# Residual sum as an identity product on TensorE, layer-norm statistics on ScalarE, transposed tokens loaded one slot earlier: an attention and mixture-of-experts kernel on one core

## The chip, the core and the metric

The kernel runs on one core of one Trainium2 chip. A core has TensorE (PE; its weight loads are listed as PEld), VectorE (DVE), ScalarE (ACT), GpSimd (POOL) and SyncE (SP), each with an instruction queue of its own that is worked in order; they meet only at semaphores. The metric is the device time of one execution in microseconds (us). Before the change the median of three runs is 789.91 us (789.37 to 792.03).

## The reference, cut to what matters

4096 tokens of 256 numbers, as 32 tiles of 128. Layer one: attention among the 16 heads of one token (not among tokens), output projection, residual, layer norm. Layer two: a mixture of eight experts, two for each token, residual, layer norm.

```python
q = x @ Wq + bq;  kv = (x @ Wdown + bdown) @ Wup + bup      # q, k, v: 16 heads of 16, rotary on q and k
att = softmax(einsum('bthd,btgd->bthg', q, k) / sqrt(16))    # 16 x 16 scores in each token
out = einsum('bthg,btgd->bthd', att, v) @ Wout + bout
x1 = layernorm(x + out)                                      # (r - mean) / sqrt(var + 1e-5)
gate = softmax(x1 @ Wg.T); top two experts, weights renormalised
x2 = layernorm(x1 + sum over experts of weight * ((a * sigmoid(b)) @ Wo + bo)),  a, b = split(x1 @ W1[e].T + b1[e])
```

## The kernel before, in words

There are three stages: attention, norm and routing, tile by tile (the first 443 us or so); the experts' hidden layer in 71 blocks of 128 rows; and a late stage of 32 tiles that gathers, projects and norms. The change touches the first stage alone.

The first stage is a software pipeline of slots. In slot s each engine does its part for a different tile; `tile_of(m, j, lag, steady)` gives tile s - lag - 2, with s = 8m + j. Every engine's code has one function `slot(m, j, steady)`, and the order of the text in it is the order of its queue. The steps of one tile, with the lag in brackets:

- SP loads the transposed tokens `xt` [-2] into one of four buffers when kv of four tiles before is done (L391 to L394), and the tokens `xtok` [0] when the residual of four tiles before is done (L386 to L390). It stores x1 [4], waits for that store to land (L395 to L400), and in every fourth slot loads a megabyte of expert weights (L405).
- TensorE: latent [-2] (L499), q and k, v [-1] (L508 to L514), scores [1] (L480: the sum over 16 head dimensions, as 16 fp32 products of the identity with the products that GpSimd has formed), transposes of the normalised attention output [3] (L490), output projection y [3] (L525, L526; eight more columns, D to D + E, carry the router's logits). In its queue, scores come first, then transposes, latent, q, kv, y, and in every fourth slot the count products of the routing (L531 to L538).
- GpSimd: the products q times k [0] (L755, `sprod`), the power that makes rstd [4] (L765), two pieces of the weights' low halves in half of the slots (L769), and two indirect DMAs that scatter x1 to the experts' rows (L784).
- VectorE: softmax's maximum and difference [1] (L964 smax, L974 sdiff), sum, weighted values and their reduction [2] (L933 zsum, L941 vprod, L995 osum, L1017 onorm), and the norm's part [4]: residual (L886), router sum (L890), bn_stats (L903), bn_aggr (L918), variance plus epsilon (L924 veps). In every fourth slot, from slot 10 on, it also routes a group of four tiles; its 29 small instructions are written between the others.
- ScalarE: exponential of the router (L620), copies of ot (L628), latent (L634), q, lx, kv (L649 to L656), the exponential (L642), and the norm's application x1 [4] (L668 to L674: negated mean, shift, result), and every fourth slot a cast of weights (L679).

The residual's lines on VectorE, and the product into whose sum the tokens could go, on TensorE:

```python
dve.wait_ge(y_ready, t4 + 1)
dve.tensor_tensor(res[:, b4], ps_y[:, 0:D], xtok[:, jt4 % GT], ALU.add).then_inc(ln_step, 1)
dve.tensor_tensor(lraw[:, jt4], ps_y[:, D:D + E], lx[:, jt4], ALU.add).then_inc(lraw_ready, 1)

pe.matmul(ps_y[:, 0:D + E], ot[:, c], wout[:, c], start=(c == 0), stop=False)
mm = pe.matmul(ps_y[:, 0:D + E], ones_b[:], by_split[:], start=False, stop=True)
```

`ps_y` is one PSUM bank without a second buffer: y of a tile waits until `lraw_ready` of the tile before, which stands behind the residual on VectorE. `ln_step` counts four steps for each tile.

Of the kernel before, what the change touches and what calls it, by code (L numbers as in the profile page):

```python
# [22 lines left out]
ALU = mybir.AluOpType  # L23
# [3 lines left out]
P = 128  # L27
# [41 lines left out]
def postln_kernel(nc, d, out):  # L69

    with ExitStack() as ctx:
# [6 lines left out]
        def sem(name):  # L78
            return ctx.enter_context(nc.semaphore(name))
# [34 lines left out]
        def sb1(name, shape, dt=F32):  # L114
            return stage1.enter_context(nc.sbuf_tensor(name, shape, dt))
# [15 lines left out]
        onorm = sb1("onorm", [P, 2, D])  # L131
        ot = sb1("ot", [P, NC, P])
        res = sb1("res", [P, 2, D])
        stats = sb1("stats", [P, 6])
        mv = sb1("mv", [P, 2, 2])
        veps = sb1("veps", [P, 2])
        neg_mean = sb1("neg_mean", [P, 1])
        mean_shift = sb1("mean_shift", [P, U])
        mhalf = sb1("mhalf", [P, 1])
        rstd = sb1("rstd", [P, U])  # L140
# [114 lines left out]
        ot_ready, ot_copied = sem("ot_ready"), sem("ot_copied")  # L255
        y_ready, ln_step = sem("y_ready"), sem("ln_step")
        rstd_ready, x1_ready = sem("rstd_ready"), sem("x1_ready")
        lat_ones, count_consts, consts_in = sem("lat_ones"), sem("count_consts"), sem("consts_in")
        x1_stored = sem("x1_stored")
        lx_copied, lraw_ready = sem("lx_copied"), sem("lraw_ready")  # L260
# [68 lines left out]
        def rounds(m, j, lag):  # L329

            return m * 2 + (j - lag - 2) // GT + 1
# [40 lines left out]
        def _(sp):  # L372
# [12 lines left out]
            def slot(m, j, steady):  # L385
                t, jt, live, past = tile_of(m, j, 0, steady)  # L386
                if live:
                    if past(GT):
                        sp.wait_ge(ln_step, LN * (t - GT) + 1)
                    sp.dma_start(xtok[:, jt % GT], d["x"][t]).then_inc(x_in[jt % GT], 16)  # L390
                t, jt, live, past = tile_of(m, j, -2, steady)  # L391
                if live and past(GT):
                    sp.wait_ge(kv_ready, t - GT + 1)
                    sp.dma_start(xt[:, jt % GT], d["xT"][t]).then_inc(xt_in[jt % GT], 16)  # L394
                t, jt, live, past = tile_of(m, j, 4, steady)  # L395
                if live:
                    sp.wait_ge(x1_ready, t + 1)
                    sp.dma_start(x1_dram[t], x1[:, jt]).then_inc(x1_stored, 16)
                    sp.wait_ge(x1_stored, 16 * (t + 1))
                    after_waits(sp)  # L400
                if j % GT == 1 and (steady or m * 2 + j // GT < E):
                    g = m * 2 + j // GT
                    if steady or g > 0:
                        sp.wait_ge(w1_lo_done, W1C * g)
                    sp.dma_start(w1_raw[:], d["w1"][g]).then_inc(w1_in, 16)  # L405

                if not steady and m == 0 and j == GT:
                    for name, buf in (("wo", wo), ("bo", bo), ("iota_p", iota_p)):
                        sp.dma_start(buf[:], d[name]).then_inc(w2_in, 16)
                    sp.wait_ge(zeros_set, 1)  # L410
                    for k in range(NB - USED):
                        sp.dma_start(routed_x[ZROW + k * BR:ZROW + (k + 1) * BR], zeros[:]).then_inc(tails_zeroed, 16)
# [35 lines left out]
        def _(pe):  # L448
# [20 lines left out]
            def slot(m, j, steady):  # L469
# [47 lines left out]
                if live:  # L517
                    if not past(1):
                        pe.wait_ge(gate_set, 1)
                        pe.wait_ge(bias_step, 2 * SPLIT)  # L520
                    pe.wait_ge(ot_copied, t + 1)
                    if past(1):
                        pe.wait_ge(lraw_ready, t)
                    for c in range(NC):
                        pe.matmul(ps_y[:, 0:D + E], ot[:, c], wout[:, c], start=(c == 0), stop=False)  # L525
                    mm = pe.matmul(ps_y[:, 0:D + E], ones_b[:], by_split[:], start=False, stop=True)  # L526
                    mm.then_inc(y_ready, 1)

# [77 lines left out]
        def _(act):  # L606
            act.dma_start(xt[:, 0], d["xT"][0]).then_inc(xt_in[0], 16)
            act.dma_start(wq[:], d["wq"]).then_inc(wq_in, 16)
            act.wait_ge(w_in, 16 * WEIGHT_LOADS)

            def slot(m, j, steady):
                if m == T // U and j == 4:
                    act.wait_ge(scores_ready, T)
                    for e in range(E):
                        act.dma_start(b1[:, e], d["b1"][e]).then_inc(b1_in, 16)

                q, k, live, past = group_of(m, j, steady)
                if live:
# [40 lines left out]
                if live:  # L659
                    act.wait_ge(rstd_ready, t + 1)  # L660
                    if past(1):
                        act.wait_ge(x1_ready, t)
                    if past(U):
                        act.wait_ge(scattered[jt % GT], 16 * TOPK * (rounds(m, j, 4) - 2))
                        act.wait_ge(x1_stored, 16 * (t - U + 1))
                        act.wait_ge(route_step, ROUTE * (m * 2 + (j - 6) // GT - 1))
                    inverse = rstd[:, jt:jt + 1]
                    act.activation(neg_mean[:], mv[:, jt % 2, 0:1], ACT.Copy, scale=-1.0).then_inc(shift_step, 1)  # L668
                    act.wait_ge(shift_step, 2 * t + 1)
                    act.activation(mean_shift[:, jt:jt + 1], neg_mean[:], ACT.Copy, scale=inverse).then_inc(shift_step, 1)  # L670
                    act.wait_ge(shift_step, 2 * t + 2)

                    act.activation(x1[:, jt], res[:, jt % 2], ACT.Identity, bias=mean_shift[:, jt:jt + 1],
                                   scale=inverse).then_inc(x1_ready, 1)  # L674
# [56 lines left out]
        def _(pool):  # L731
# [2 lines left out]
            pool.dma_start(ones[:], d["ones"]).then_inc(ones_in, 16)  # L734
            pool.memset(mhalf[:], -0.5).then_inc(const_set, 1)
            pool.wait_ge(const_set, 1)
            pool.memset(lat[LAT:LAT + 1], 1.0).then_inc(lat_ones, 1)
            pool.wait_ge(lat_ones, 1)
            pool.wait_ge(before_in, 16)
# [94 lines left out]
        def _(dve):  # L834
# [24 lines left out]
            def slot(m, j, steady):  # L859
# [16 lines left out]
                at = ROUTE * q  # L876
                of_group = slice(k * GT, (k + 1) * GT)

                if live4:
                    dve.wait_ge(y_ready, t4 + 1)  # L880
                    dve.wait_ge(x_in[jt4 % GT], 16 * rounds(m, j, 4))
                    if past4(2):
                        dve.wait_ge(x1_ready, t4 - 1)
                    if past4(1):
                        dve.wait_ge(ln_step, LN * t4)
                    dve.tensor_tensor(res[:, b4], ps_y[:, 0:D], xtok[:, jt4 % GT], ALU.add).then_inc(ln_step, 1)  # L886
                    dve.wait_ge(lx_copied, t4 + 1)
                    if past4(U):
                        dve.wait_ge(route_step, ROUTE * (m * 2 + (j - 6) // GT - 1))
                    dve.tensor_tensor(lraw[:, jt4], ps_y[:, D:D + E], lx[:, jt4], ALU.add).then_inc(lraw_ready, 1)  # L890
                if routed:

                    dve.wait_ge(x1_ready, GT * (q + 1))
# [4 lines left out]
                    dve.tensor_tensor(lshift[:], wg_sum.rearrange("p (o e) -> p o e", o=1).broadcast_to([P, GT, E]),  # L898
                                      mean_shift[:, of_group].rearrange("p (t o) -> p t o", o=1).broadcast_to([P, GT, E]),
                                      ALU.mult).then_inc(route_step, 1)  # L900
                if live4:
                    dve.wait_ge(ln_step, LN * t4 + 1)
                    dve.bn_stats(stats[:], res[:, b4]).then_inc(ln_step, 1)  # L903
                if routed:
                    dve.wait_ge(route_step, at + 2)
                    dve.tensor_tensor(logits[:], lscaled, lshift[:], ALU.add).then_inc(route_step, 1)
# [3 lines left out]
                    dve.tensor_tensor(gdiff[:], logits[:], gmax.rearrange("p (t o) -> p t o", o=1).broadcast_to([P, GT, E]),  # L910
                                      ALU.subtract).then_inc(route_step, 1)

                if live4:
                    dve.wait_ge(ln_step, LN * t4 + 2)
                    if past4(2):
                        dve.wait_ge(rstd_ready, t4 - 1)
                    after_waits(dve)
                    dve.bn_aggr(mv[:, b4], stats[:]).then_inc(ln_step, 1)  # L918
                if routed:
                    dve.wait_ge(gexp_ready, q + 1)  # L920
                    dve.tensor_reduce(gz[:], gexp[:], AX.X, ALU.add).then_inc(route_step, 1)
                if live4:
                    dve.wait_ge(ln_step, LN * t4 + 3)
                    dve.tensor_scalar(veps[:, b4:b4 + 1], mv[:, b4, 1:2], LN_EPS, None, ALU.add).then_inc(ln_step, 1)  # L924
                if routed:
                    dve.wait_ge(route_step, at + 6)
                    dve.reciprocal(gzinv, gz[:]).then_inc(route_step, 1)
# [1 line left out]
                if live2:  # L929
                    dve.wait_ge(exp_ready, t2 + 1)  # L930
                    if past2(1):
                        dve.wait_ge(norm_step, NORM * t2)
                    dve.tensor_reduce(zsum[:], ps_p[:, 0:HG].rearrange("p (h g) -> p h g", h=H), AX.X,  # L933
                                      ALU.add).then_inc(norm_step, 1)
                if routed:
                    dve.wait_ge(route_step, at + 7)
                    dve.tensor_tensor(score[:], gexp[:], gzinv.rearrange("p (t o) -> p t o", o=1).broadcast_to([P, GT, E]),
                                      ALU.mult).then_inc(route_step, 1)
# [255 lines left out]
```

## Time and profile before

| what | value |
|---|---|
| median of three runs | 789.91 us |
| the profiled execution | 789.36 us |
| its span, first to last instruction | 787.0 us |
| mean granted TensorE clock | 0.937 of full speed |
| busy, TensorE | 651.6 us (83%) |
| busy, VectorE | 626.9 us (80%) |
| busy, GpSimd | 472.0 us (60%) |
| busy, ScalarE | 256.7 us (33%) |

How to read it: the shares are means over three stages with different limits, so a change to one stage is read from that stage's stretches and timeline, not from these totals. Busy time of TensorE counts pipelined products that overlap, and so overstates it. A row of a timeline gives start (us), duration (us), engine, line, operation, output and inputs, shape, count, and in brackets the engine's idle time before it with what ended it.

### The profile page before, as it was taken

The page shows a single profiled execution, that of the slowest core. Times are in us where ns is not written, and L with a number is a line of the kernel's source. Part 1 is how long each engine was busy: PE and PEld are TensorE (multiplying, and loading weights), DVE is VectorE, ACT ScalarE, POOL GpSimd, SP SyncE. Part 2 cuts the span into 40 slices and gives each one's busy share as a digit, 9 for nine tenths or more (in the row PEclk, how much of TensorE's full clock was granted, in tenths as well). Part 3 has the DMA queues.
Part 4 walks back from the last instruction along what each step waited for, and adds up shares of the span by engine and source line. Part 5 has one row for each costly group of instructions (what it writes and reads, how often), then busy time and mean ns, then how long its engine had stood idle before and what let it go on. Part 6 is the DMA issues. An engine that isn't in the chain of part 4 may idle for free.

```text
span 787.0 us, 11984 instructions
## 1 busy us (share of the span) xinstructions
PE 651.6 (83%) x3252; PEld 457.2 (58%) x3252; DVE 626.9 (80%) x1129; ACT 256.7 (33%) x585; POOL 472.0 (60%) x322
## 2 busy tenths in 40 slices
PE   4999989899899798998862149999999999477874
PEld 3787777767677576776741125555545554365753
DVE  1499999999999999999999527777777777376875
ACT  3013132232312222222211225555555554243341
POOL 4887769979799797998941622222222221677771
PEclk9899999999999999999995569999999999699998
DMA  8010121311312222112115524344334433678783
GB/s 263 23 67 28 34 81 47 116 53 54 107 48 76 78 68 101 53 55 101 47 41 183 198 72 141 136 141 142 138 131 141 141 138 119 205 222 272 236 252 108
DMA packets 58332, 91.71 MB, mean 117 GB/s; under 512 B 7997, under 2 KB 40509, under 8 KB 57246
## 3 DMA queue, kind: packets, MB, share of 16 engines
q1 hardware_dynamic: 43774, 56.34, 21.4%
q0 software_dynamic: 8256, 25.31, 10.2%
q10 hardware_dynamic: 6240, 9.32, 3.4%
q8 instruction: 29, 0.48, 0.3%
q14 instruction: 33, 0.27, 0.1%
HBM read 53.58 MB, written 37.36 MB: 116 GB/s over the span
## 4 chain that ended last, share of the span: by engine, by line
PE 29%; issue 28%; DVE 27%; POOL 12%; DMA 2%; ACT 1%; DVEq 0%; POOLq 0%; SPq 0%; ACTq 0%
DVE ps_o L995 16%; POOL sprod L821 7%; PE ps_kv L575 4%; PE ps_t L575 4%; PE ps_q L575 4%; PE ps_s L575 4%; PE ps_p L575 4%; PE ps_y L575 4%; PE ps_o L561 2%; PE ps_s L480 2%; DVE zsum L933 1%; POOL sprod L755 1%; DVE res L886 1%; POOL routed_x L784 1%; DVE stats L903 1%
## 5 line engine op out<-in xcount | busy, mean ns | idle before, releaser
L755 POOL TENSOR_TENSOR sprod<-qt,kv 128x4096 f32<-128x4096 f32 x32 | 229.1, 7161 | 57.2 <-ACT qt L649 43.3
L480 PE MATMUL ps_s<-sprod,eye 128*128 128x256 f32 x1024 | 230.8, 384 | 17.6 <-DVE sdiff L974 13.4
L480 PEld LDWEIGHTS ps_s<-sprod,eye 128*128 128x128 f32 x1024 | 193.7, 192 | 52.3 <-issue 22.7
L799 POOL TENSOR_TENSOR w_raw<-xrow,w_raw 128x256 bf16<-128x256 f32 x71 | 47.6, 670 | 159.2 <-ACT w_raw L701 159.2
L995 DVE TENSOR_REDUCE ps_o<-vprod 128x256 f32<-128x4096 f32 x32 | 141.3, 4416 | 0.0
L941 DVE TENSOR_TENSOR vprod<-ps_p,kv 128x4096 f32<-128x4096 f32 x32 | 141.2, 4414 | 0.0
L821 POOL DMA_INDIRECT sprod<-routed_g,pick x64 | 64.7, 1011 | 23.6 <-issue 16.7
L784 POOL DMA_INDIRECT routed_x<-x,posi x64 | 64.3, 1005 | 18.7 <-issue 15.2
L628 ACT COPY ot<-ps_t 128x256 f32<-128x256 f32 x32 | 11.9, 372 | 179.7 <-PE ps_t L499 113.7
L1110 DVE SCALAR_TENSOR_TENSOR w_raw<-sprod,comb 128x512 f32<-128x512 f32 x32 | 24.0, 751 | 32.0 <-ACT sprod L715 32.0
L499 PE MATMUL ps_t<-xt,wdown 128*128 128x128 f32 x128 | 23.9, 312 | 28.2 <-DMA xt<-in_xT_dram 19.6
L715 ACT ACTIVATE sprod<-sprod,comb 128x512 f32<-128x512 f32 x32 | 23.1, 722 | 64.5 <-DMA sprod<-routed_g,pick 64.5
L695 ACT COPY xts<-ps_o 128x512 bf16<-128x512 bf16 x71 | 41.5, 585 | 6.5 <-PE ps_o L561 3.1
L561 PEld LDWEIGHTS ps_o<-eye_b,w_raw 128*128 128x128 bf16 x284 | 21.9, 99 | 31.2 <-issue 13.2
L561 PE MATMUL ps_o<-eye_b,w_raw 128*128 128x128 bf16 x284 | 27.8, 221 | 14.4 <-POOL w_raw L799 14.4
L499 PEld LDWEIGHTS ps_t<-xt,wdown 128*128 128x128 f32 x128 | 18.2, 203 | 35.0 <-DMA xt<-in_xT_dram 26.0
L525 PE MATMUL ps_y<-wout,ot 128*128 128x264 f32 x128 | 36.9, 412 | 1.8 <-ACT ot L628 1.8
L642 ACT ACTIVATE ps_p<-sdiff 128x256 f32<-128x256 f32 x32 | 12.4, 388 | 79.2 <-DVE sdiff L974 79.0
L525 PEld LDWEIGHTS ps_y<-wout,ot 128*128 128x128 f32 x128 | 25.9, 205 | 20.8 <-issue 15.0
L508 PE MATMUL ps_q<-wq,xt 128*128 128x264 f32 x128 | 37.3, 418 | 0.0
L769 POOL TENSOR_TENSOR w_lo<-w_raw,w_hi 128x512 bf16<-128x512 f32 x32 | 36.3, 1152 | 0.0
L514 PE MATMUL ps_kv<-wup,lat 65*128 65x512 f32 x64 | 35.4, 636 | 0.0
(178 smaller groups left out, 1155.7 us busy)
## 6 DMA issues: line engine op xcount, KB each, us to landing
routed_g<-vprod SPq DMA_DIRECT2D x71, 256.0 KB, 2.0
xrow<-routed_x SPq DMA_DIRECT2D x71, 128.0 KB, 2.0
w_raw<-in_w_dram SPq DMA_DIRECT2D x8, 1024.0 KB, 4.8
xtok<-in_x_dram SPq DMA_DIRECT2D x32, 128.0 KB, 2.1
x_dram<-x SPq DMA_DIRECT2D x32, 128.0 KB, 1.7
sprod<-in_b_dram ACTq DMA_DIRECT2D x8, 512.0 KB, 7.7
x<-x_dram SPq DMA_DIRECT2D x32, 128.0 KB, 3.4
out_dram<-vprod ACTq DMA_DIRECT2D x8, 512.0 KB, 4.7
```

Of the source, the lines that this page charges most:

```text
L480: mm = pe.matmul(ps_s[:, 0:HG], eye[:], sprod[:, b, k], start=(k == 0), stop=(k == DH - 1))
L499: mm = pe.matmul(ps_lat, wdown[:, c], xt[:, jt % GT, c], start=(c == 0), stop=(c == NC - 1))
L525: pe.matmul(ps_y[:, 0:D + E], ot[:, c], wout[:, c], start=(c == 0), stop=False)
L561: tr = pe.transpose(ps_xt[:, at:at + P], xsplit[:, jb, s, c * P:(c + 1) * P], eye_b[:])
L575: mm = pe.matmul(hidden_bank[jb][half][:], xts[:, jb, x, kc], w[:, bass.ds(e, 1), at:at + HID].rearrange("p o n -> p (o n)"), start=(n == ...
L695: act.copy(xts[:, jb].rearrange("p s c n -> p (s c n)"), ps_xt[:, 0:2 * NC * BR]).then_inc(xt_copied, 1)
L755: pool.tensor_tensor(sprod[:, b].rearrange("p d (h g) -> p d h g", h=H), qr, kr, ALU.mult).then_inc(sprod_ready, 1)
L784: pool.indirect_dma_start(routed_x, bass.IndirectOffsetOnAxis(ap=posi[:, k, n, s:s + 1], axis=0), x1[:, k * GT + n], None).then_inc(scatte ...
L799: pool.tensor_tensor(xsplit[:, jb, 1], xrow[:, jb], xsplit[:, jb, 0], ALU.subtract).then_inc(x_lo_done, 1)
L821: pool.indirect_dma_start(yg[:, jt, s], None, routed_g, bass.IndirectOffsetOnAxis(ap=pick[:, k, n, s:s + 1], axis=0)).then_inc(gathered[jt ...
L941: dve.tensor_tensor(vprod[:].rearrange("p (h d) g -> p h d g", h=H), ps_p[:, 0:HG].rearrange("p (h o g) -> p h o g", h=H, o=1).broadcast_t ...
L995: dve.tensor_reduce(osum, vprod[:], AX.X, ALU.add).then_inc(norm_step, 1)
```

## The change

TensorE adds the tokens to the output projection by a product with the identity, so that `ps_y` holds the residual sum. ScalarE copies it to `res` and sums it along the row in the same instruction, forms the negated mean, squares the centred row with a sum, and scales that to variance plus epsilon. VectorE keeps only the router sum of the norm's part, behind zsum instead of at the head of the slot. SP loads `xt` with lag -3 instead of -2, and `xtok` waits for TensorE's y instead of VectorE's residual. The constant epsilon is set once by GpSimd.

```diff
@@ SP
-                        sp.wait_ge(ln_step, LN * (t - GT) + 1)
+                        sp.wait_ge(y_ready, t - GT + 1)
                     sp.dma_start(xtok[:, jt % GT], d["x"][t]).then_inc(x_in[jt % GT], 16)
-                t, jt, live, past = tile_of(m, j, -2, steady)
+                t, jt, live, past = tile_of(m, j, -3, steady)
                 if live and past(GT):
                     sp.wait_ge(kv_ready, t - GT + 1)
@@ TensorE
                         pe.wait_ge(lraw_ready, t)
+                        pe.wait_ge(ln_step, LN * (t - 1) + 1)
                     for c in range(NC):
                         pe.matmul(ps_y[:, 0:D + E], ot[:, c], wout[:, c], start=(c == 0), stop=False)
+                    pe.wait_ge(x_in[jt % GT], 16 * rounds(m, j, 3))
+                    pe.matmul(ps_y[:, 0:D], eye[:], xtok[:, jt % GT], start=False, stop=False)
                     mm = pe.matmul(ps_y[:, 0:D + E], ones_b[:], by_split[:], start=False, stop=True)
@@ ScalarE, at the head of the slot, ahead of the router's exponential
+                t, jt, live, past = tile_of(m, j, 4, steady)
+                if live:
+                    b = jt % 2
+                    act.wait_ge(y_ready, t + 1)
+                    if past(1):
+                        act.wait_ge(ln_step, LN * t)
+                    if past(2):
+                        act.wait_ge(x1_ready, t - 1)
+                    act.activation(res[:, b], ps_y[:, 0:D], ACT.Copy, accum_out=xsum[:]).then_inc(ln_step, 1)
+                    act.wait_ge(ln_step, LN * t + 1)
+                    act.activation(neg_mean[:, b:b + 1], xsum[:], ACT.Copy, scale=-1.0 / D).then_inc(ln_step, 1)
+                    act.wait_ge(ln_step, LN * t + 2)
+                    act.activation(junk[:], res[:, b], ACT.Square, bias=neg_mean[:, b:b + 1], accum_out=sqsum[:]).then_inc(ln_step, 1)
+                    act.wait_ge(ln_step, LN * t + 3)
+                    if past(2):
+                        act.wait_ge(rstd_ready, t - 1)
+                    act.activation(veps[:, b:b + 1], sqsum[:], ACT.Identity, bias=eps[:], scale=1.0 / D).then_inc(ln_step, 1)
@@ ScalarE, x1
-                    act.activation(neg_mean[:], mv[:, jt % 2, 0:1], ACT.Copy, scale=-1.0).then_inc(shift_step, 1)
-                    act.wait_ge(shift_step, 2 * t + 1)
-                    act.activation(mean_shift[:, jt:jt + 1], neg_mean[:], ACT.Copy, scale=inverse).then_inc(shift_step, 1)
-                    act.wait_ge(shift_step, 2 * t + 2)
+                    act.activation(mean_shift[:, jt:jt + 1], neg_mean[:, jt % 2:jt % 2 + 1], ACT.Copy, scale=inverse).then_inc(shift_step, 1)
+                    act.wait_ge(shift_step, t + 1)
@@ VectorE, head of the slot
-                if live4:
-                    dve.wait_ge(y_ready, t4 + 1)
-                    dve.wait_ge(x_in[jt4 % GT], 16 * rounds(m, j, 4))
...
-                    dve.tensor_tensor(res[:, b4], ps_y[:, 0:D], xtok[:, jt4 % GT], ALU.add).then_inc(ln_step, 1)
...
-                    dve.tensor_tensor(lraw[:, jt4], ps_y[:, D:D + E], lx[:, jt4], ALU.add).then_inc(lraw_ready, 1)
...
-                    dve.bn_stats(stats[:], res[:, b4]).then_inc(ln_step, 1)
...
-                    dve.bn_aggr(mv[:, b4], stats[:]).then_inc(ln_step, 1)
...
-                    dve.tensor_scalar(veps[:, b4:b4 + 1], mv[:, b4, 1:2], LN_EPS, None, ALU.add).then_inc(ln_step, 1)
@@ VectorE, behind zsum
+                if live4:
+                    dve.wait_ge(y_ready, t4 + 1)
+                    dve.wait_ge(ln_step, LN * t4 + 1)
+                    dve.wait_ge(lx_copied, t4 + 1)
+                    if past4(U):
+                        dve.wait_ge(route_step, ROUTE * (m * 2 + (j - 6) // GT - 1))
+                    dve.tensor_tensor(lraw[:, jt4], ps_y[:, D:D + E], lx[:, jt4], ALU.add).then_inc(lraw_ready, 1)
```

## Rows read from the trace of the kernel before

**Rows 1.** Stretches of four tiles: length, busy per engine, clock, DMA share.

```profile
203.48:253.73 50.25, 44.15 (x215) 34.97 (x215) 49.09 (x85) 13.47 (x38) 43.29 (x21) 1.00 0.22 74
303.98:354.20 50.22, 45.62 (x215) 36.03 (x215) 49.06 (x85) 13.47 (x38) 43.24 (x21) 0.97 0.22 74
```

The columns are TensorE, its weight loads, VectorE, ScalarE, GpSimd (us, instructions), granted clock, DMA share, GB/s.

**Rows 2.** VectorE's timeline, one plain slot.

```profile
230.33 0.41 DVE L886 TENSOR_TENSOR res<-ps_y,xtok 128x256 f32<-128x256 f32 x1
230.66 0.16 DVE L890 TENSOR_TENSOR ps_o<-ps_y,lx 128x8 f32<-128x8 f32 x1
230.78 0.43 DVE L903 BATCH_NORM_STATS2 stats<-res 128x6 f32<-128x256 f32 x1
...
231.67 0.42 DVE L933 TENSOR_REDUCE zsum<-ps_p 128x16 f32<-128x256 f32 x1
...
236.90 0.42 DVE L974 TENSOR_TENSOR sdiff<-ps_s,smax 128x256 f32<-128x256 f32 x1
...
241.69 0.42 DVE L1017 TENSOR_TENSOR onorm<-ps_o,zinv 128x256 f32<-128x256 f32 x1
242.03 0.41 DVE L886 TENSOR_TENSOR res<-ps_y,xtok 128x256 f32<-128x256 f32 x1
```

**Rows 3.** VectorE's timeline in the start-up, before the first statistics.

```profile
45.32 0.42 DVE L1017 TENSOR_TENSOR onorm<-ps_o,zinv 128x256 f32<-128x256 f32 x1
45.84 0.43 DVE L933 TENSOR_REDUCE zsum<-ps_p 128x16 f32<-128x256 f32 x1
```

**Rows 4.** VectorE's timeline, a routed slot, and the last group's routing.

```profile
203.48 0.41 DVE L886 TENSOR_TENSOR res<-ps_y,xtok 128x256 f32<-128x256 f32 x1
...
205.55 0.19 DVE L927 RECIPROCAL ps_o<-gz 128x4 f32<-128x4 f32 x1
205.65 0.41 DVE L933 TENSOR_REDUCE zsum<-ps_p 128x16 f32<-128x256 f32 x1
...
437.76 0.20 DVE L895 TENSOR_TENSOR ps_o<-ps_o,rstd 128x32 f32<-128x32 f32 x1 [1.88 <-ACT x L673]
...
439.24 0.18 DVE L927 RECIPROCAL ps_o<-gz 128x4 f32<-128x4 f32 x1
```

**Rows 5.** TensorE's timeline: a slot without waits, and a later slot's scores.

```profile
52.62 7.07 PE L480 MATMUL ps_s<-sprod,eye 128*128 128x256 f32 x32
...
62.06 1.05 PE L525 MATMUL ps_y<-wout,ot 128*128 128x264 f32 x4
62.95 0.28 PE L526 MATMUL ps_y<-by_split,ones_b 128*128 128x264 bf16 x1
...
237.47 7.14 PE L480 MATMUL ps_s<-sprod,eye 128*128 128x256 f32 x32 [0.60 <-DVE sdiff L974]
```

**Rows 6.** Waits from 45 to 440 us: total us, times, longest.

```profile
POOL sprod L755 <- ACT qt L649: 43.3, 21, 5.9
...
PE ps_t L499 <- DMA xt<-in_xT_dram: 19.6, 22, 2.2
```

**Rows 7.** GpSimd's timeline, a long and a short slot.

```profile
227.03 7.16 POOL L755 TENSOR_TENSOR sprod<-qt,kv 128x4096 f32<-128x4096 f32 x1 [0.85 <-ACT qt L649]
...
239.47 7.17 POOL L755 TENSOR_TENSOR sprod<-qt,kv 128x4096 f32<-128x4096 f32 x1
...
248.70 0.97 POOL L784 DMA_INDIRECT routed_x<-x,posi  x1 [0.30 <-issue]
```

**Rows 8.** ScalarE: timeline of a slot, and its table loads in groups by line.

```profile
238.47 0.22 ACT L668 ACTIVATE neg_mean<-mv 128x1 f32<-128x1 f32 x1
...
239.05 0.60 ACT L673 ACTIVATE x<-res,mean_shift,rstd 128x256 f32<-128x256 f32 x1
245.87 0.37 ACT L628 COPY ot<-ps_t 128x256 f32<-128x256 f32 x1 [6.22 <-PE ps_t L499]
...
L634 ACT ACT_TABLE_LOAD x1 | 1.3, 1283 | 7.6 <-PE ps_t L499 7.6
L682 ACT ACT_TABLE_LOAD x1 | 1.3, 1283 | 0.0
```

**Rows 9.** TensorE's timeline in the drain, the last tile.

```profile
432.07 2.13 PE L525 MATMUL ps_y<-wout,ot 128*128 128x264 f32 x4 [0.46 <-ACT ot L628]
433.99 0.42 PE L526 MATMUL ps_y<-by_split,ones_b 128*128 128x264 bf16 x1
```

More of the change, by code:

```diff
@@ L133, in postln_kernel @@
         res = sb1("res", [P, 2, D])
-        stats = sb1("stats", [P, 6])
-        mv = sb1("mv", [P, 2, 2])
+        junk = sb1("junk", [P, D])
+        xsum = sb1("xsum", [P, 1])
+        sqsum = sb1("sqsum", [P, 1])
+        eps = sb1("eps", [P, 1])
         veps = sb1("veps", [P, 2])
-        neg_mean = sb1("neg_mean", [P, 1])
+        neg_mean = sb1("neg_mean", [P, 2])
         mean_shift = sb1("mean_shift", [P, U])
@@ L257, in postln_kernel @@
         rstd_ready, x1_ready = sem("rstd_ready"), sem("x1_ready")
+        eps_set = sem("eps_set")
         lat_ones, count_consts, consts_in = sem("lat_ones"), sem("count_consts"), sem("consts_in")
@@ L609, in _ @@
             act.wait_ge(w_in, 16 * WEIGHT_LOADS)
+            act.wait_ge(eps_set, 1)
             def slot(m, j, steady):
@@ L736, in _ @@
             pool.wait_ge(const_set, 1)
+            pool.memset(eps[:], LN_EPS).then_inc(eps_set, 1)
+            pool.wait_ge(eps_set, 1)
             pool.memset(lat[LAT:LAT + 1], 1.0).then_inc(lat_ones, 1)
@@ L877, in slot @@
                 of_group = slice(k * GT, (k + 1) * GT)
-                if live4:
-                    dve.wait_ge(y_ready, t4 + 1)
-                    dve.wait_ge(x_in[jt4 % GT], 16 * rounds(m, j, 4))
[L882 to L885, printed above, removed]
-                    dve.tensor_tensor(res[:, b4], ps_y[:, 0:D], xtok[:, jt4 % GT], ALU.add).then_inc(ln_step, 1)
-                    dve.wait_ge(lx_copied, t4 + 1)
-                    if past4(U):
-                        dve.wait_ge(route_step, ROUTE * (m * 2 + (j - 6) // GT - 1))
-                    dve.tensor_tensor(lraw[:, jt4], ps_y[:, D:D + E], lx[:, jt4], ALU.add).then_inc(lraw_ready, 1)
                 if routed:
@@ L900, in slot @@
                                       ALU.mult).then_inc(route_step, 1)
-                if live4:
-                    dve.wait_ge(ln_step, LN * t4 + 1)
-                    dve.bn_stats(stats[:], res[:, b4]).then_inc(ln_step, 1)
                 if routed:
@@ L911, in slot @@
                                       ALU.subtract).then_inc(route_step, 1)
[L913 to L917, printed above, removed]
-                    dve.bn_aggr(mv[:, b4], stats[:]).then_inc(ln_step, 1)
                 if routed:
@@ L921, in slot @@
                     dve.tensor_reduce(gz[:], gexp[:], AX.X, ALU.add).then_inc(route_step, 1)
-                if live4:
-                    dve.wait_ge(ln_step, LN * t4 + 3)
-                    dve.tensor_scalar(veps[:, b4:b4 + 1], mv[:, b4, 1:2], LN_EPS, None, ALU.add).then_inc(ln_step, 1)
                 if routed:
```

## The prediction

> **What bounds the kernel now.** I read first the busy times by stretch, over stretches of four tiles (50.2 us each) of the attention stage [rows 1]: VectorE is busy 49.1 of 50.2 us, TensorE 44 to 46, GpSimd 43.3, ScalarE 13.5. So this stage runs at VectorE's pace, with two engines close behind. The median of the runs, 789.91 us, is 0.55 above the profiled execution (789.36; span 787.0), so a saving worked out on the trace is taken off the median.
>
> Second, VectorE's timeline. A plain slot (one tile) goes from one residual sum at 230.33 to the next at 242.03, 11.70 us, with no wait that matters [rows 2]. Every fourth slot also routes a group of four tiles; I call it the routed slot, and it takes 50.25 - 3 x 11.70 = 15.15. Third, TensorE's timeline and the waits: TensorE's scores wait for VectorE's sdiff [rows 5]; GpSimd's product waits for ScalarE's copy of q, which stands behind the exponential of that sdiff [rows 6]. Both follow VectorE, so a microsecond off VectorE is a microsecond off the slot until it overtakes one of them.
>
> **VectorE, plain slot.** Residual, bn_stats, bn_aggr and veps leave; the small router sum (L890) moves behind zsum. Before, onorm to zsum is 242.03 - 241.69 = 0.34 and then, from residual to zsum, 231.67 - 230.33 = 1.34: 1.68 in all, of which L890 is 0.12 [rows 2]. Afterwards zsum comes directly behind onorm and waits for its completion. What this costs is seen in the start-up, where no statistics stand between: 45.84 - 45.32 = 0.52 [rows 3]; a pair such as residual and bn_stats, 0.04 from end to start, would make it 0.46 [rows 2]. I take 0.52, the same two instructions. With 0.12 for L890 that is 0.64. Saved: **1.04 us**, slot 10.66.
>
> **VectorE, routed slot.** Before, the residual starts at 203.48 and zsum at 205.65, 2.17 with 0.34 of onorm ahead of it: 2.51. There the statistics partly fill waits of the routing chain, so less than their time goes. The chain without them is seen in the last group, where nothing stands between: L895 at 437.76 to the reciprocal L927 at 439.24, 1.48, and 0.10 more to zsum (205.55 to 205.65) [rows 4]. With onorm's 0.34 and L890's 0.12: 2.04. Saved: **0.47 us**.
>
> **Count.** Slots 6 to 35 hold both statistics and the large products. Seven of them are routed (10, 14, ... 34), 23 plain: 23 x 1.04 + 7 x 0.47 = **27.2 us**; a group falls from 50.25 to 50.25 - 3 x 1.04 - 0.47 = 46.66.
>
> **TensorE.** The identity product is two fp32 passes of 256 columns. Four such passes of 264 in the output projection take 62.95 - 62.06 = 0.89, so two take 0.44. A slot without waits runs from 52.62 to 63.23 at the latest (62.95 + 0.28), 10.61 [rows 5]; with the product 11.05, four times 44.2 plus the short count products. By busy times it is 44.15 + 4 x 0.44 = 45.9 [rows 1], which counts overlaps. Both lie below 46.66: hidden behind VectorE, with 0.8 to 2 us per group to spare. If that cover were gone, 0.44 per tile would show. The product's new waits are the residual copy of the tile before and the token load; behind them on PE stand the count products and the next scores. Both should be met: the token load is issued three slots ahead of its use, and the copy is costed below, under ScalarE.
>
> **Transposed tokens.** TensorE waited 19.6 us in 22 places for them, 2.2 at worst [rows 6]. Loaded one slot earlier, they have 10 us more. VectorE's pace hides these waits now, so their going is worth nothing by itself; it is TensorE's reserve. On SP's queue the token load now waits for TensorE's y instead of VectorE's residual, which came later; behind it stand the transposed load, the x1 store and the weight load, all as many as before. Cost: none.
>
> **ScalarE.** Four instructions come, at the head of its slot; neg_mean (0.22) leaves the later place. Residual copy 0.37 (the copy of ot has its shape), neg_mean 0.22, veps 0.22 [rows 8]. A square that reads a bias and sums is in no row: between 0.37 (the copy) and 0.60 (L673, same size, two pointers), I take 0.5, nearest a form with one pointer. The summing output has no row either: bounded by 0 and one more narrow instruction, 0.22, for each of two. Sum 1.3, and 0.04 for each of four dependences: 1.5, at most 2.1. ScalarE sits idle 6.22 us ahead of ot [rows 8], so this is covered. It ends x1 at 239.65 (239.4 without neg_mean), so the residual copy is done at 239.9; VectorE needs it for L890 at 241.69 + 0.52 + 0.34 = 242.55 [rows 2, 8]: 2.6 us early. TensorE's next y, some 7 us later, has it too. Behind L890 on VectorE stands vprod, so a late copy would cost VectorE its full delay.
>
> **Drain.** Behind the last tile nothing covers: TensorE is at low clock there, the projection's four passes taking 433.99 - 432.07 = 1.92 [rows 9], so the product costs 0.96. VectorE's chain from residual to veps (some 1.4 by [rows 2]) becomes ScalarE's 1.5, and neg_mean's 0.24 goes from behind it: about 0, between -0.2 and +0.5. Total **+1.0**.
>
> Forecast: 789.91 - 27.2 + 1.0 = **763.7 us**. Bounds: onorm to zsum at 0.46, 23 x 0.06 = 1.4 less; L890 at 0.2 instead of 0.12, 30 x 0.08 = 2.4 more; drain +0.5. Its own range is 762 to 767.
>
> **Rivals.** (1) **GpSimd becomes the bound.** Two of four slots take 239.47 - 227.03 = 12.44, two take 249.67 - 239.47 = 10.20 (its end is 248.70 + 0.97) [rows 7]: 45.3 per group without a wait, 1.4 under VectorE's 46.66. It falls behind in the long slots by up to 2 x (12.44 - 10.66) = 3.6; the product that ends at 234.19 (227.03 + 7.16) is used at 237.47 [rows 5, 7], a reserve of 3.3. Against it: the routed slot gives time back. For it: each extra 0.7 us in a GpSimd slot puts the group at 48.1; then 2.15 of 3.59 is saved, and the time is 789.9 - 27.2 x 0.60 + 1 = 774.6. Chance 0.13.
>
> (2) **A table load for each switch between Exp and Square.** The trace shows 1283 ns for a load ahead of Sigmoid, and none in the attention stage between Exp, Copy and Identity: the other stands ahead of the first activation [rows 8]. Whether Square shares their table no row tells. If not, a load stands ahead of each exponential, behind its wait. In plain slots the idle time takes it, but in the routed slot VectorE waits for gexp: 7 x 1.28, and two loads, 2.6, in the drain, +11.6: 775.3. Chance 0.06. The Trainium skill, ScalarE: Activation LUTs, section "Table sets: the hidden batching unit", says functions are loaded by named sets, with cheap ones such as copy and identity in every set; it doesn't name Square among those, and by its rule a switch for each tile is what this change risks. That the trace shows no load between Exp and Identity agrees with the page.
>
> (3) **Slower: TensorE's clock falls in the routed slot.** With transposed tokens early, TensorE reaches the count products sooner and waits there for member, the one long gap left. One group of the trace ran at a granted clock of 0.97, between the levels 1.2 and 2.4 GHz, and cost TensorE 45.62 - 44.15 = 1.5 us [rows 1]. Scores end at 244.61 (237.47 + 7.14), 4.0 ahead of the next sdiff (236.90 + 11.70 = 248.60) [rows 2, 5]; with a slot shorter by 1.04 some 3 are left, and beyond that VectorE waits. If the whole score product behind the gap ran at 1.2 GHz, 7.1 us more, VectorE would lose 4.1 per group against 3.59 gained: 7 x 0.5 + 1 above before, 794.5. Against it: the gaps of now (up to 2.2 us, then the wait for member) cost 1.5 at most, half of the cover. Chance 0.05.
>
> (4) **It doesn't free VectorE**: L890 waits for the residual copy as long as was saved. The copy would have to come 2.6 + 1.04 us late each slot; no row shows ScalarE that full. 790. Chance 0.04.
>
> **Numbers.** Forecast 0.72, rivals 0.13, 0.06, 0.05, 0.04. A measurement can tell about 0.3% (2.4 us) from no change. Faster: 0.72 + 0.13 + 0.06 = 0.91; same 0.04; slower 0.05. The range 760 to 774 takes in the forecast with its bounds and the milder half of (1) and (2), and leaves some 0.2 out.
>
> **What would show it.** Right: groups of 46.7 us in the attention stage, VectorE still busy over 97% of them, zsum directly behind onorm at 0.5, L890 without idle time, no wait of TensorE for transposed tokens, GpSimd's idle time per group down from 50.2 - 43.3 = 7 us to some 3, and the later stages as long as now. Wrong: VectorE idle ahead of smax (scores late: TensorE or GpSimd), ahead of L890 (ScalarE late) or ahead of gz (table loads), or a group over 47.5 us.

## The result, and the profile after

The median falls from 789.66 to 763.62 us (four runs each): ratio 0.9666, 95% interval 0.9645 to 0.9688, so between 24.6 and 28.0 us less. The forecast was 763.7; it starts from 789.91, the median of three of these four runs before.

Stretches of four tiles in the attention stage, after (columns as in [rows 1]):

```profile
218.42:264.94 46.52, 45.45 (x229) 37.38 (x228) 45.45 (x69) 18.56 (x58) 43.39 (x21) 1.00 0.24 80
311.46:357.98 46.52, 44.61 (x218) 36.61 (x217) 45.47 (x69) 18.52 (x58) 43.37 (x21) 0.96 0.22 77
```

A group takes 46.52 us where it took 50.25 [rows 1], and VectorE is still busy 45.45 of it, 98%. ScalarE has 5 us more, GpSimd as much as before in less time. VectorE's timeline after, two plain slots and the head of a routed one:

```profile
218.42 0.42 DVE L1025 TENSOR_TENSOR onorm<-ps_o,zinv 128x256 f32<-128x256 f32 x1
218.94 0.42 DVE L934 TENSOR_REDUCE zsum<-ps_p 128x16 f32<-128x256 f32 x1
219.28 0.17 DVE L942 TENSOR_TENSOR ps_o<-ps_y,lx 128x8 f32<-128x8 f32 x1
219.36 4.42 DVE L949 TENSOR_TENSOR vprod<-ps_p,kv 128x4096 f32<-128x4096 f32 x1
...
229.04 0.42 DVE L1025 TENSOR_TENSOR onorm<-ps_o,zinv 128x256 f32<-128x256 f32 x1
...
239.66 0.42 DVE L1025 TENSOR_TENSOR onorm<-ps_o,zinv 128x256 f32<-128x256 f32 x1
240.00 0.19 DVE L908 TENSOR_TENSOR ps_o<-ps_o,rstd 128x32 f32<-128x32 f32 x1
...
241.25 0.19 DVE L925 TENSOR_REDUCE gz<-gexp 128x4 f32<-128x32 f32 x1 [0.29 <-ACT gexp L645]
241.47 0.19 DVE L928 RECIPROCAL ps_o<-gz 128x4 f32<-128x4 f32 x1
241.56 0.41 DVE L934 TENSOR_REDUCE zsum<-ps_p 128x16 f32<-128x256 f32 x1
```

A plain slot is 229.04 - 218.42 = 10.62. zsum comes 0.52 behind onorm, as in [rows 3]; the router sum (now L942) has no idle time in front of it and takes 219.36 - 219.28 = 0.08. In the routed slot L908 to the reciprocal takes 241.47 - 240.00 = 1.47, where the last group of [rows 4] took 1.48. Of the 23 plain slots one took 10.87; what held it is not shown. ScalarE's timeline, the same slot, and the router's exponential in the routed one:

```profile
215.55 0.60 ACT L696 ACTIVATE x<-res,mean_shift,rstd 128x256 f32<-128x256 f32 x1
216.05 0.36 ACT L632 ACTIVATE res<-ps_y 128x256 f32<-128x256 f32 x1
216.32 0.19 ACT L632 ACTIVATION_READ_ACCUMULATOR res<-ps_y 128x1 f32 x1
216.54 0.20 ACT L634 ACTIVATE neg_mean<-xsum 128x1 f32<-128x1 f32 x1
216.77 0.51 ACT L636 ACTIVATE junk<-res,neg_mean 128x256 f32<-128x256 f32 x1
217.19 0.19 ACT L636 ACTIVATION_READ_ACCUMULATOR junk<-res,neg_mean 128x1 f32 x1
217.41 0.29 ACT L640 ACTIVATE veps<-sqsum,eps 128x1 f32<-128x1 f32 x1
223.19 0.37 ACT L653 COPY ot<-ps_t 128x256 f32<-128x256 f32 x1 [5.49 <-PE ps_t L502]
...
240.99 0.23 ACT L645 ACTIVATE gexp<-gdiff 128x32 f32<-128x32 f32 x1 [2.00 <-DVE gdiff L920]
```

The residual copy starts straight behind x1 of the slot before and is done at 216.4; VectorE's router sum wants it at 219.28, 2.9 later. The statistics end at 217.70, and 5.49 us of idle time are left ahead of ot. TensorE's timeline:

```profile
202.47 0.18 PE L541 MATMUL ps_r<-member,before_b 128*128 128x8 bf16 x1 [1.91 <-DVE member L995]
...
202.85 8.72 PE L483 MATMUL ps_s<-sprod,eye 128*128 128x256 f32 x32
...
215.37 7.07 PE L483 MATMUL ps_s<-sprod,eye 128*128 128x256 f32 x32
...
225.70 0.59 PE L531 MATMUL ps_y<-xtok,eye 128*128 128x256 f32 x2
226.13 0.28 PE L532 MATMUL ps_y<-by_split,ones_b 128*128 128x264 bf16 x1
226.25 7.07 PE L483 MATMUL ps_s<-sprod,eye 128*128 128x256 f32 x32
```

The product costs 226.13 - 225.70 = 0.43, and TensorE's slot 226.25 - 215.37 = 10.88, with no idle time in it. That is 0.26 more than VectorE's plain slot: TensorE falls behind in three plain slots and catches up in the routed one, where it waits for member (1.91 us in the row above). The scores behind that wait end at 202.85 + 8.72 = 211.57. VectorE's smax reads them, and here are that row and, from the kernel before, the same instruction in the slot of [rows 2]:

```profile
213.23 0.36 DVE L972 TENSOR_REDUCE smax<-ps_s 128x16 f32<-128x256 f32 x1
```

```profile
236.50 0.36 DVE L964 TENSOR_REDUCE smax<-ps_s 128x16 f32<-128x256 f32 x1
```

GpSimd's timeline:

```profile
215.71 7.18 POOL L780 TENSOR_TENSOR sprod<-qt,kv 128x4096 f32<-128x4096 f32 x1
...
228.18 7.19 POOL L780 TENSOR_TENSOR sprod<-qt,kv 128x4096 f32<-128x4096 f32 x1
...
238.41 7.17 POOL L780 TENSOR_TENSOR sprod<-qt,kv 128x4096 f32<-128x4096 f32 x1
```

12.47 for a long slot and 10.23 for a short one, as before [rows 7]. The drain, TensorE's timeline and then VectorE's:

```profile
405.51 2.13 PE L529 MATMUL ps_y<-wout,ot 128*128 128x264 f32 x4 [0.46 <-ACT ot L653]
407.43 1.06 PE L531 MATMUL ps_y<-xtok,eye 128*128 128x256 f32 x2
408.28 0.42 PE L532 MATMUL ps_y<-by_split,ones_b 128*128 128x264 bf16 x1
```

```profile
412.06 0.20 DVE L908 TENSOR_TENSOR ps_o<-ps_o,rstd 128x32 f32<-128x32 f32 x1 [2.58 <-ACT x L696]
```

Here the product costs 408.28 - 407.43 = 0.85, at a granted clock of 0.50 (1.2 GHz). From the last onorm (403.88) to L908 it is 8.18 us, where it was 437.76 - 430.44 = 7.32 [rows 4]: 0.86 more.

**The sum of the trace.** From the first tile's onorm to the last tile's (32 of them): 430.44 - 45.32 = 385.12 before, 403.88 - 47.08 = 356.80 after, 28.3 less; the drain gives 0.9 back, 27.5 in all, within the interval of the runs. The span fell by 24.1 only, because in this execution the start-up was 1.8 longer (first onorm at 47.08, not 45.32) and everything behind L908 1.6 longer.

### The profile page after: what moved, and what is told of

It reads as the page before. It is cut to its first block, busy times and chain, and to the rows that moved or that the text cites. A ratio compares the mean times of both kernels' runs of the same rounds, so it can differ in the third digit from the quotient of the medians.

```text
span 762.9 us, 12121 instructions
## 1 busy us (share of the span) xinstructions
PE 654.0 (86%) x3293; PEld 468.7 (61%) x3316; DVE 597.3 (78%) x1001; ACT 297.6 (39%) x745; POOL 473.2 (62%) x323
## 4 chain that ended last, share of the span: by engine, by line
PE 30%; issue 28%; DVE 27%; POOL 11%; DMA 1%; ACT 1%; DVEq 0%; POOLq 0%; SPq 0%; ACTq 0%
DVE ps_o L1003 18%; POOL sprod L846 7%; PE ps_kv L581 4%; PE ps_t L581 4%; PE ps_q L581 4%; PE ps_s L581 4%; PE ps_p L581 4%; PE ps_y L581 4%; PE ps_s L483 2%; PE ps_o L567 2%; DVE onorm L1025 1%; POOL routed_x L809 1%; POOL rstd L854 1%; DVE smax L972 1%; POOL sprod L780 1%
## 5 line engine op out<-in xcount | busy, mean ns | idle before, releaser
L780 POOL TENSOR_TENSOR sprod<-qt,kv 128x4096 f32<-128x4096 f32 x32 | 229.4, 7169 | 34.5 <-ACT kv L681 26.2
L483 PE MATMUL ps_s<-sprod,eye 128*128 128x256 f32 x1024 | 233.5, 387 | 4.8 <-POOL sprod L780 3.7
L483 PEld LDWEIGHTS ps_s<-sprod,eye 128*128 128x128 f32 x1024 | 196.7, 194 | 36.3 <-POOL sprod L780 4.2
L567 PEld LDWEIGHTS ps_o<-eye_b,w_raw 128*128 128x128 bf16 x284 | 21.9, 99 | 31.1 <-issue 12.8
L511 PE MATMUL ps_q<-wq,xt 128*128 128x264 f32 x128 | 34.7, 395 | 0.0
L596 PE MATMUL ps_q<-eye,w_raw 128*128 128x128 f32 x64 | 10.9, 295 | 26.7 <-DVE w_raw L1118 26.7
L972 DVE TENSOR_REDUCE smax<-ps_s 128x16 f32<-128x256 f32 x32 | 12.0, 376 | 27.8 <-PE ps_s L483 27.8
L517 PE MATMUL ps_kv<-wup,lat 65*128 65x512 f32 x64 | 33.7, 607 | 0.0
```

The costliest lines, as they stand in the source:

```text
L483: mm = pe.matmul(ps_s[:, 0:HG], eye[:], sprod[:, b, k], start=(k == 0), stop=(k == DH - 1))
L567: tr = pe.transpose(ps_xt[:, at:at + P], xsplit[:, jb, s, c * P:(c + 1) * P], eye_b[:])
L780: pool.tensor_tensor(sprod[:, b].rearrange("p d (h g) -> p d h g", h=H), qr, kr, ALU.mult).then_inc(sprod_ready, 1)
```

## The experiments

Each ratio is against runs of the kernel before that were taken beside it; their medians lie between 789.66 and 791.02.

**The parts taken apart.** First the early tokens, alone and left out:

```diff
-                t, jt, live, past = tile_of(m, j, -3, steady)
+                t, jt, live, past = tile_of(m, j, -2, steady)
```

> The changed kernel with the transposed tokens loaded as late as before. Theory (VectorE's instructions set the pace, TensorE has 1.9 us per group in reserve): the wait for the tokens comes back only where they are late, in the slot behind a weight load, and is paid from the reserve: 763.6 to 765.5. Rival (TensorE is the bound, and the early tokens made the gain): TensorE's old waits, some 2.1 us per group and more, come on top: 775 or more.

Measured: 762.76 us, ratio 0.9664 (0.9648 to 0.968). The waits of TensorE from 45 to 400 us, in this kernel:

```profile
PE ps_t L502 <- DMA xt<-in_xT_dram: 10.5, 6, 2.8
...
PE ps_r L541 <- DVE member L995: 4.0, 1, 4.0
```

Six waits of up to 2.8 us come back, in the routed slots, and take the place of the wait for member there (12.8 in 6 with the tokens early). VectorE's slots keep their 10.62 and 14.64.

And the kernel before with the opposite edit, -2 to -3:

> The kernel before with nothing but the transposed tokens one slot earlier. Theory: VectorE's pace hid those waits, so no change: 789 to 791, while TensorE's waits for the tokens (19.6 us) go to nearly 0 and turn up as waits for sdiff and member. Rival (the early tokens are a part of the gain): 770 to 785.

Measured: 790.41, ratio 1.0007 (0.999 to 1.0023). The waits of TensorE over the same stretch:

```profile
PE ps_r L535 <- DVE member L987: 20.2, 6, 3.4
PE ps_s L480 <- DVE sdiff L974: 12.2, 12, 1.5
```

The 19.6 us of [rows 6] are gone. The wait for member has grown by nearly as much (in the kernel before it was 1.9 in 2 over this stretch), that for sdiff has not (13.4 in 20). So the tokens' edit buys nothing, neither before nor after.

Then the changed kernel with the statistics on ScalarE but without the identity product; the residual and the router sum stand at the head of VectorE's slot as before, and ScalarE sums `res`:

```diff
-                    pe.matmul(ps_y[:, 0:D], eye[:], xtok[:, jt % GT], start=False, stop=False)
...
-                    act.activation(res[:, b], ps_y[:, 0:D], ACT.Copy, accum_out=xsum[:]).then_inc(ln_step, 1)
+                    act.activation(junk[:], res[:, b], ACT.Copy, accum_out=xsum[:]).then_inc(ln_step, 1)
...
+                    dve.tensor_tensor(res[:, b4], ps_y[:, 0:D], xtok[:, jt4 % GT], ALU.add).then_inc(ln_step, 1)
```

> Residual still summed on VectorE, no identity product; mean and variance on ScalarE; tokens early. Theory (sum of VectorE's instructions): a plain slot loses bn_stats, bn_aggr and veps, 0.89 us, and the router sum keeps zsum off onorm's completion, so no new wait; a routed slot loses 0.19: 23 x 0.89 + 7 x 0.19 = 21.8, drain +0.5: 768.5 (767 to 770). Rival (moving the residual is what counts, ScalarE's chain is late without it): 780 or more.

Measured: 773.95, ratio 0.9801 (0.9785 to 0.9817), 5.5 us worse than expected. Plain slots are 10.75 (the theory gives 11.70 - 0.89 = 10.81), but routed slots are 15.62 and not 14.96. ScalarE's timeline and VectorE's in a routed slot:

```profile
244.48 0.42 ACT L625 ACTIVATE junk<-res 128x256 f32<-128x256 f32 x1 [3.06 <-DVE res L904]
...
245.90 0.29 ACT L633 ACTIVATE veps<-sqsum,eps 128x1 f32<-128x1 f32 x1
246.10 0.21 ACT L638 ACTIVATE gexp<-gdiff 128x32 f32<-128x32 f32 x1
```

```profile
246.34 0.19 DVE L930 TENSOR_REDUCE gz<-gexp 128x4 f32<-128x32 f32 x1 [0.94 <-ACT gexp L638]
```

ScalarE waits 3.06 us for VectorE's residual at the head of its slot. The router's exponential stands behind the four statistics in the same queue, and VectorE waits for it. To see whether this order is the cause, the next kernel has the exponential ahead of the statistics:

```diff
+                q, k, live, past = group_of(m, j, steady)
+                if live:
+                    act.wait_ge(route_step, ROUTE * q + 5)
+                    act.activation(gexp[:], gdiff[:], ACT.Exp).then_inc(gexp_ready, 1)
                 t, jt, live, past = tile_of(m, j, 4, steady)
...
-                q, k, live, past = group_of(m, j, steady)
-                if live:
-                    act.wait_ge(route_step, ROUTE * q + 5)
-                    act.activation(gexp[:], gdiff[:], ACT.Exp).then_inc(gexp_ready, 1)
```

> The statistics alone, as in the run that came out at 774 instead of 768.5, with the router's exponential placed ahead of the statistics in ScalarE's queue. Theory: there the exponential stood behind statistics that could start only with VectorE's residual, and VectorE waited 0.94 instead of 0.29 us for it in each routed slot; now routed slots go from 15.6 to 14.95 and 7 x 0.65 = 4.6 come back: 769.4 (768.5 to 771). Rival (the miss lies elsewhere, in the drain or in TensorE): 773 to 775.

Measured: 768.46, ratio 0.9715 (0.9698 to 0.9733). Routed slots are 14.97, and the row on VectorE's timeline reads:

```profile
243.42 0.19 DVE L930 TENSOR_REDUCE gz<-gexp 128x4 f32<-128x32 f32 x1 [0.30 <-ACT gexp L624]
```

So that was the miss. In the whole change the order does no harm: the residual sum lies ready in `ps_y` a slot earlier, ScalarE is done with the statistics early, and its exponential waits 2.00 us for VectorE's gdiff (row at 240.99). Last, the kernel before with the product and the early tokens but without the statistics; ScalarE only copies `ps_y` to `res`:

```diff
+                    pe.matmul(ps_y[:, 0:D], eye[:], xtok[:, jt % GT], start=False, stop=False)
...
+                    act.copy(res[:, jt % 2], ps_y[:, 0:D]).then_inc(ln_step, 1)
...
-                    dve.tensor_tensor(res[:, b4], ps_y[:, 0:D], xtok[:, jt4 % GT], ALU.add).then_inc(ln_step, 1)
```

> Identity product on TensorE, ScalarE copies the residual sum, statistics still on VectorE; tokens early. Theory: VectorE loses the residual alone, 0.33 us in each of 30 slots, 9.9; drain +1.0: 780.8 (779.5 to 782.5). Together with the statistics alone that is 31.7 us saved on VectorE, more than the whole change's 28.3 in its trace, because the whole change lays zsum directly behind onorm and pays its completion, 0.18 in 23 slots. Rival (TensorE's product costs what it saves): 788 or more.

Measured: 780.82, ratio 0.9889 (0.9872 to 0.9905). Plain slots 11.32, routed 14.83. By plain slot the two parts save 11.70 - 10.75 = 0.95 and 11.70 - 11.32 = 0.38, together 1.33; the whole change saves 1.08. Of the difference, 0.25, 0.18 is that zsum waits behind onorm (0.52 instead of 0.34), and some 0.05 that the router sum is cheaper without the residual or bn_stats beside it (0.07 instead of 0.12 in both runs), which both parts count.

**How far the other engines are.** Products of a tile of zeros, one or three more for each tile, on TensorE; they leave the sum as it is:

```diff
+                    for _ in range(1):
+                        pe.matmul(ps_y[:, 0:D], eye[:], zeros[:], start=False, stop=False)
```

> The changed kernel with one more identity product for each tile (of a tile of zeros, so the sum stays). Theory: 0.44 us per slot makes TensorE's group 4 x 11.32 + 0.4 = 45.7 us, still under VectorE's 46.5, so only the drain pays, 0.85: 764.5 (763.5 to 766). Rival (TensorE already sets the pace): 30 x 0.44 more, 776 or more.

> The same with three more products. Theory: TensorE's slot is 12.20 us, its group 49.2, 2.7 over VectorE's, and TensorE becomes the bound: 7 x 2.7 and some for the slots outside, drain 2.6: 786 (781 to 791). Rival (TensorE has much more in reserve than its timeline shows): under 770.

Measured: 765.33 us with one, ratio 0.9693 (0.9669 to 0.9716); 785.63 with three, ratio 0.9943 (0.9924 to 0.9962). With one, VectorE's slots stay at 10.62 and 14.64, but for two at 11.31 ahead of the first routed slot, where five plain slots follow each other and TensorE's 10.88 + 0.43 shows. With three, a group runs 10.61, 11.45, 12.17, 14.88 (onorm to onorm on VectorE), 49.1, and its waits show

```profile
DVE smax L975 <- PE ps_s L484: 16.0, 15, 1.4
```

12.17 is TensorE's 10.88 and three times 0.43: TensorE is the bound then, by the sum of its start-to-start times.

GpSimd, with one or two more powers of one column in each slot:

```diff
+                    pool.tensor_tensor(pjunk[:], veps[:, b:b + 1], mhalf[:], ALU.pow).then_inc(pool_extra, 1)
```

> The changed kernel with one more small power on GpSimd in each slot, some 0.55 to 0.65 us. Theory: GpSimd's group goes from 45.3 to 47.5 to 47.9 us, 1.0 to 1.4 over VectorE's 46.5, and GpSimd becomes the bound: 763.6 + 7 x 1.0 to 1.4, 769 to 774, with VectorE waiting for scores. Rival 1 (GpSimd is the bound already): 7 x 2.2 to 2.6 more, 780 or more. Rival 2 (GpSimd far from the bound): 763.6.

> The changed kernel with two extra powers on GpSimd in each slot instead of one. Theory: GpSimd's lag adds up from group to group and costs nothing until it has used up a reserve of some 3.5 us (with one extra, 0.9 per group, the first longer slot was the fourth routed one). Two extras make its group 49.6, 3.1 over VectorE's; the reserve is gone after the first group and the rest is paid in full: 763.6 + 7 x 3.1 - 3.5 = 781.8 (778 to 785). Rival (no reserve; one extra costs some 0.07 per slot): twice the first cost, 768.

Measured: 765.7 with one, ratio 0.9691 (0.9669 to 0.9712); 779.44 with two, ratio 0.9849 (0.9831 to 0.9867). One extra cost 2.1 and not the 5 to 10 expected. The routed slots in their order, onorm to onorm, are with one extra 14.64, 14.63, 14.63, 15.17, 15.32, 15.53, 15.87; with two 14.64, 15.31, 18.05, 18.05, 17.80, 18.06, 17.85. Plain slots stay as they were. GpSimd falls behind by a fixed amount in each group, 0.9 us with one extra, and waits on other engines that cost nothing take this up first. TensorE's timeline with one extra, late in the stage, in two slots next to each other:

```profile
366.14 7.17 PE L485 MATMUL ps_s<-sprod,eye 128*128 128x256 f32 x32 [0.76 <-POOL sprod L783]
...
379.10 10.04 PE L485 MATMUL ps_s<-sprod,eye 128*128 128x256 f32 x32 [3.41 <-POOL sprod L783]
```

So the scores come late, but VectorE waits for them in the last routed slot only (0.66 and 0.76 in the two runs). The other routed slots become longer by GpSimd's lag in two other ways: rstd, which stands behind the product in its queue, comes late, and one small instruction of VectorE lasts longer. With two extras, ScalarE's row and VectorE's in the slot of 17.80 that starts at 293.71:

```profile
294.77 0.30 ACT L696 ACTIVATE mean_shift<-neg_mean,rstd 128x1 f32<-128x1 f32 x1 [3.74 <-POOL rstd L793]
```

```profile
295.73 0.20 DVE L916 TENSOR_TENSOR ps_o<-ps_o,rstd 128x32 f32<-128x32 f32 x1 [1.60 <-ACT x L699]
...
297.40 0.19 DVE L933 TENSOR_REDUCE gz<-gexp 128x4 f32<-128x32 f32 x1 [0.71 <-ACT gexp L648]
...
304.40 1.22 DVE L997 TENSOR_SCALAR vsum_eps<-vsum 128x4 f32<-128x4 f32 x1
```

ScalarE waits for rstd, x1 comes late, and the routing's first instruction starts 2.02 behind onorm instead of 0.34. The router's exponential, behind x1 and the statistics on ScalarE, costs 0.41 more. The rest is vsum_eps, 1.22 instead of 0.16: it ends at 305.62, as GpSimd's product does (298.42 + 7.17 = 305.59). Together 3.15 of the 3.16 by which this slot is longer than 14.64. With one extra, ScalarE's wait for rstd grows from group to group, 0.39, 1.27, 2.16, until the first longer slot, 15.17; there vsum_eps takes 0.58, 0.42 of the 0.53 lost. With two extras a late group takes 10.61 + 10.62 + 10.62 + 18.05 = 49.9, and GpSimd's product four slots apart (259.90 and 309.80) 49.9 as well (49.6 was expected): the full rate, once those waits are used up.

**A faster order.** In plain slots zsum moves behind vprod and zinv between smax and sdiff, so that neither zsum nor sdiff stands directly behind the instruction whose result it waits for:

```diff
-                if live2:
-                    dve.wait_ge(exp_ready, t2 + 1)
...
                     dve.tensor_tensor(lraw[:, jt4], ps_y[:, D:D + E], lx[:, jt4], ALU.add).then_inc(lraw_ready, 1)
...
                        ALU.mult).then_inc(vprod_ready, 1)
+                if not routed:
+                    if live2:
+                        dve.tensor_reduce(zsum[:], ps_p[:, 0:HG].rearrange("p (h g) -> p h g", h=H), AX.X,
+                                          ALU.add).then_inc(norm_step, 1)
```

> The changed kernel with another order on VectorE in plain slots: router sum, vprod, zsum, smax, zinv, sdiff, so that neither zsum waits for onorm nor smax's result is waited for with nothing between. Theory: 0.20 to 0.22 us less in each of 23 slots, group 45.9, still above GpSimd's 45.3 and TensorE's 44: 758.8 (758 to 760.5). Rival (GpSimd is the bound already at 46.5): no gain, 763.6.

Measured: 758.8, ratio 0.9607 (0.9588 to 0.9627): faster than both kernels, the intervals of the two ratios lying apart. VectorE's timeline, a plain slot:

```profile
216.23 0.42 DVE L1041 TENSOR_TENSOR onorm<-ps_o,zinv 128x256 f32<-128x256 f32 x1
216.57 0.16 DVE L943 TENSOR_TENSOR ps_o<-ps_y,lx 128x8 f32<-128x8 f32 x1
216.64 4.41 DVE L953 TENSOR_TENSOR vprod<-ps_p,kv 128x4096 f32<-128x4096 f32 x1
220.97 0.41 DVE L963 TENSOR_REDUCE zsum<-ps_p 128x16 f32<-128x256 f32 x1
221.31 0.41 DVE L984 TENSOR_REDUCE smax<-ps_s 128x16 f32<-128x256 f32 x1
221.64 0.24 DVE L989 RECIPROCAL zinv<-zsum 128x16 f32<-128x16 f32 x1
221.80 0.38 DVE L998 TENSOR_TENSOR sdiff<-ps_s,smax 128x256 f32<-128x256 f32 x1
...
226.55 0.42 DVE L1041 TENSOR_TENSOR onorm<-ps_o,zinv 128x256 f32<-128x256 f32 x1
```

10.32 instead of 10.62, more than the 0.22 expected: onorm is followed at once (0.34), and the steps from vprod to osum close up too. The group is 45.57 now, 0.3 above GpSimd's 45.3; by these times a further cut on VectorE would meet GpSimd, which was not tried.

## Why the prediction was right

- **The bound.** VectorE's own instructions set the slot before and after; it is busy 98% of a group, and neither TensorE, GpSimd nor ScalarE ends a wait of it in the steady stage, but for gexp in each routed slot, 0.29, which is part of the 1.47 (0.15 before, where bn_aggr stood in front of it). Shown by the slots and by the runs that slow TensorE or GpSimd a little and cost 1.7 and 2.1 us. GpSimd's idle time per group is 46.52 - 43.39 = 3.1, the 3 that was named as a sign.
- **VectorE, plain slot.** 1.04 was forecast, 1.08 measured. onorm to zsum came out at the 0.52 taken from the start-up; the term that was off is the router sum: 0.12 had been carried over from its old place, and it takes 0.08 in the new one. In [rows 2] bn_stats stood behind it and started 0.04 after the residual's end (230.74 to 230.78), so part of the 0.12 was a wait for the residual. Over 30 slots that is 1.2, and 27.2 + 1.1 is the 28.3 measured.
- **VectorE, routed slot.** 0.47 forecast; 15.15 - 14.63 = 0.52 measured, 0.05 more, again the router sum. The last group's chain, which had nothing between its instructions, was the right row to read: 1.48 there, 1.47 here.
- **TensorE.** The product 0.44 forecast, 0.43 measured; its slot 10.88, under the 11.05 bound; hidden, with 1.9 us of idle time left in the routed slot shown. One more product was hidden too but for two slots, three were not. The second bound, 45.9 by busy times, could not have settled it: the other stretch of [rows 1] gives 45.62 + 1.76 = 47.4, above 46.66, and the busy times after are 45.45 and 44.61. They count overlaps; the slot read from start to start does not.
- **Transposed tokens.** Worth nothing: shown both ways. As a reserve they weren't needed either: without them the waits fit into the time that TensorE has left.
- **ScalarE.** The chain takes 217.70 - 216.05 = 1.65, between the 1.5 taken and the 2.1 allowed. Each summing output costs a row of its own, 0.19, so this term lay at its upper bound. All of it is covered: 5.5 us of idle time ahead of ot are left in the slot shown, 3.46 in the shortest of its group.
- **Drain.** +1.0 forecast, +0.9 measured.
- **The sum.** The trace gives 28.3 - 0.9 = 27.5 where 26.2 was forecast; the medians give 26.0, with an interval from 24.6 to 28.0. That the medians meet the forecast to 0.1 is luck. The start-up differs between executions: the first onorm lies at 45.32 in the execution before and between 45.6 and 47.1 in those of all other kernels here, 46.99 in the one whose only edit is the early tokens. What lies behind the last group's L908 takes 347.6 to 351.7 in the traces here, 349.2 in the kernel before and 350.8 after. Whether the change makes the start-up or the later stages longer by a part of that stays open.
- **The rivals.** (1) GpSimd is not the bound; the long slots make it lag within a group and it catches up. The run with one extra power shows how close it is. (2) No table load: Square runs between Exp, Copy and Identity, and the profile after still holds two loads in all, ahead of the first activation and of Sigmoid. (3) The clock does fall: behind two of the waits for member the scores took 8.72 and 8.82 instead of 7.07 to 7.15, at a granted clock of 0.82 for the first (202.8 to 211.6); the second lies in the group shown with 0.96. No slot became longer by it, but less was to spare than the prediction's 4.0 and "some 3". It counted from the scores' end at 244.61 to sdiff, while smax reads the scores first, 0.40 earlier, so 3.6; and TensorE's longer slot takes 0.26 more in each plain slot. The slow scores ended 1.66 ahead of smax (211.57 to 213.23), those of the next two slots 1.41 and 1.15. In the kernel before with the early tokens alone the mean granted clock was 0.927 instead of 0.937, at no cost in time. (4) The router sum never waits for the residual copy: 2.9 us early in the slot shown, where 2.6 was forecast.

## What to carry to other kernels

Price what is taken off a saturated engine by the start-to-start spacing in the stage, and look for a stretch of the same trace that already lacks the instructions (a start-up, a drain): there the waits that the removal lays bare can be read. Then compare the start-to-start times of every other engine over the same period, and ask what stands behind each moved instruction in its new queue: the order of one small exponential made 5.5 us of difference to the statistics alone (773.95 against 768.46). Taking work away lets dependent instructions close up, so look at the new order afterwards: moving zsum gave another 4.8 us.

## What the runs showed of the hardware that had not been expected

- An activation with a summing output is followed by an instruction of its own, ACTIVATION_READ_ACCUMULATOR, 0.19 us, 0.22 from its start to the next instruction's.
- On VectorE an instruction that waits for the one before started 0.10 us behind its end where it was zsum behind onorm (218.84 to 218.94), against 0.04 for the residual and bn_stats in [rows 2].
- An engine that is too slow by 2% does not show it at once: with GpSimd 0.9 us per group over VectorE, the first three routed slots kept their 14.64, and only the later ones became longer.
- VectorE's vsum_eps, a TENSOR_SCALAR of 128x4, took 0.16 in most routed slots. In the runs with extra powers it started while GpSimd's product ran in eight of them; there it took 0.58 to 1.23 and ended 0.03 to 0.05 behind that product. Small casts, copies and reciprocals on VectorE kept their times beside the product. Why vsum_eps did not is not shown.
